# A fourth SBUF slot for the weight strips of layer t2, and the block order of layer t3 in a DLRM kernel

### Which function is being tuned?

```
fm = emb_table[arange(26)[None, :], cat_idx]          # 2048 x 26 x 128
h = relu(dense_x @ Wd1 + bd1)                         # 13 -> 512
h = relu(h @ Wd2 + bd2)                               # 512 -> 256
dense = relu(h @ Wdf + bdf)                           # 256 -> 128
Z = concatenate([fm, dense[:, None, :]], axis=1)      # 27 vectors a row
S = einsum('bie,bje->bij', Z, Z)
x = concatenate([S[:, iu, ju], dense], axis=-1)       # 351 pairs + 128
x = relu(x @ Wt1 + bt1)                               # 479 -> 1024   "t1"
x = relu(x @ Wt2 + bt2)                               # 1024 -> 1024  "t2"
x = relu(x @ Wt3 + bt3)                               # 1024 -> 512   "t3"
x = relu(x @ Wt4 + bt4)                               # 512 -> 256    "t4"
return sigmoid(x @ Wo + bo)                           # 256 -> 1
```

### What does the change do?

The SBUF that `raw` held is given to a fourth slot for strips of t2 (`wt2_fourth`) once the last raw piece is split. The plan of loads counts four slots from chunk 1 on; chunk 0 still uses three. SP gains one wait (for the last piece to be split) ahead of the waits that stand before the first load. t3 takes its blocks in the order of that chunk's t2 strips: 0 to 7 in even chunks, 7 to 0 in odd ones.

By the new plan there are 29 loads: strip 4 of chunk 1 goes to the empty fourth slot without waiting for PE, four more loads follow in chunk 1, and there are four in each later chunk. A load waits for the first of four resident strips, and three strips of t2 are run before PE asks for it.

```diff
-T2_SLOTS = 3
+
+T2_SLOTS, T2_KEPT = 3, 4
...
-    held, used, slot_of, loads = [None] * T2_SLOTS, [-1] * T2_SLOTS, {}, []
+    held, used, slot_of, loads = [None] * T2_KEPT, [-1] * T2_KEPT, {}, []
...
-                k = min(range(T2_SLOTS), key=lambda j: used[j])
+                k = min(range(T2_KEPT), key=lambda j: used[j])
...
-        raw = sb("raw", [P, RAWS, 1024])
+
+        with nc.sbuf_tensor("raw", [P, RAWS, 1024], F32) as raw:
+            pass
+        wt2_fourth = sb("wt2_fourth", [P, 2, 1024], F32R)
...
-        t2_bits = wt2[:].rearrange("p k a n -> p k (a n)").bitcast(F32)
-        t2_slots = [wt2[:, k].rearrange("p a (k n) -> p a k n", n=128) for k in range(T2_SLOTS)]
+        t2_whole = [wt2[:, k] for k in range(T2_SLOTS)] + [wt2_fourth[:]]
+        t2_bits = [one.rearrange("p a n -> p (a n)").bitcast(F32) for one in t2_whole]
+        t2_slots = [one.rearrange("p a (k n) -> p a k n", n=128) for one in t2_whole]
...
+            sp.wait_ge(low_w, len(PIECES))
             for k in range(T2_SLOTS):
                 sp.wait_ge(t2_out[k], 16 * len(range(k, 8, T2_SLOTS)))
...
                     src, _, blocks, strips, _ = LAYERS[step[2]]
                     layer, m = step[2], step[3]
+                    if layer == "t3":
+
+                        blocks = [blocks[k] for k in t2_order(step[1], "t2")]
                     given = blocks_in(step, src)
```

More of the change, by code:

```diff
@@ L307, in dlrm @@
         t2_out = [sem("t2_out%d" % k) for k in range(T2_SLOTS)]
-        t2_in = [sem("t2_in%d" % k) for k in range(T2_SLOTS)]
+        t2_in = [sem("t2_in%d" % k) for k in range(T2_KEPT)]
         gather_in = [[sem("gather_in%d_%d" % (k, n)) for n in range(len(FLIPS))] for k in range(SLOTS)]
@@ L452, in keep_t2 @@
                 sp.wait_ge(low_w, T2_FIRST + m + 1)
-                sp.dma_start(split_t2[m], t2_bits[:, m % T2_SLOTS]).then_inc(t2_out[m % T2_SLOTS], 16)
+                sp.dma_start(split_t2[m], t2_bits[m % T2_SLOTS]).then_inc(t2_out[m % T2_SLOTS], 16)
             for number in range(RAWS):
@@ L474, in _ @@
                     sp.wait_ge(acc_done, used + 1)
-                sp.dma_start(t2_bits[:, k], split_t2[m]).then_inc(t2_in[k], 16)
+                sp.dma_start(t2_bits[k], split_t2[m]).then_inc(t2_in[k], 16)
             sp.wait_ge(y_out, 16 * len(PARTS))
```

### What did one profiled run look like?

How to read it: one execution, slowest core, us unless ns; L and a number is a source line. 1 busy time by engine, 2 the same in 40 slices (tenths; PEclk the granted TensorE clock), 3 DMA queues, 4 the chain that set the end, 5 groups by cost and what they waited for, 6 DMA issues and landing times.

```text
span 629.9 us, 18067 instructions
## 1 busy us (share of the span) xinstructions
PE 571.2 (91%) x8112; PEld 538.4 (85%) x8112; DVE 211.7 (34%) x438; ACT 241.0 (38%) x506; POOL 403.5 (64%) x421
## 2 busy tenths in 40 slices
PE   0997279989798999999998999999999999999998
PEld 0775268989697899999998999999999999999987
DVE  6763434523341224231431234122423142214111
ACT  1774423534342334242432344243424343424222
POOL 6777777777777777777777777777777776000000
PEclk9999659989999999999998999999999999999999
DMA  6645637893349443774368433953386336500530
GB/s 126 165 108 107 181 55 250 283 351 55 56 84 292 118 57 54 216 225 55 53 158 284 55 56 53 310 133 56 52 251 190 57 53 189 201 3 2 190 145 0
DMA packets 36309, 83.93 MB, mean 133 GB/s; under 512 B 8086, under 2 KB 23966, under 8 KB 30678
## 3 DMA queue, kind: packets, MB, share of 16 engines
q0 software_dynamic: 13312, 27.29, 26.4%
q1 hardware_dynamic: 22360, 55.30, 25.1%
q10 hardware_dynamic: 562, 0.20, 0.2%
HBM read 74.37 MB, written 8.40 MB: 131 GB/s over the span
## 4 chain that ended last, share of the span: by engine, by line
PE 72%; POOL 13%; DMA 6%; issue 6%; DVE 2%; ACT 1%; DVEq 0%
PE acc L715 57%; POOL gathered L491 13%; PE bank L747 7%; PE unit L764 5%; DMA wt<-split_t 5%; PE acc L725 1%; PE unit L778 1%; DMA gathered<-table,row_of 1%; ACT h L626 1%; DVE h L553 0%; ACT acc L627 0%; DVE feats L572 0%; DVE feats L499 0%; DVE rows L572 0%; DVE feats L498 0%
## 5 line engine op out<-in xcount | busy, mean ns | idle before, releaser
L491 POOL DMA_INDIRECT gathered<-table,row_of x416 | 402.8, 968 | 129.6 <-issue 126.4
L715 PE MATMUL acc<-h,wt 128*128 128x256 f32 (+1 forms) x2568 | 344.7, 291 | 11.3 <-DVE h L553 5.1
L715 PEld LDWEIGHTS acc<-h,wt 128*128 128x128 f32 x2568 | 321.6, 193 | 19.5 <-DVE h L553 8.7
L626 ACT ACTIVATE h<-acc,bias 128x256 fp32r<-128x256 f32 (+1 forms) x104 | 51.1, 491 | 246.6 <-PE acc L715 246.6
L553 DVE TENSOR_TENSOR h<-acc,h 128x256 fp32r<-128x256 f32 (+1 forms) x104 | 46.3, 445 | 284.6 <-ACT acc L627 269.6
L715 PE MATMUL acc<-x,wt 126*128 126x256 f32 (+2 forms) x768 | 97.1, 286 | 1.5 <-DVE h L550 1.3
L715 PEld LDWEIGHTS acc<-x,wt 126*128 126x128 f32 (+2 forms) x768 | 94.0, 193 | 5.2 <-issue 3.1
L747 PE MATMUL bank<-eye,gathered 128*128 128x128 f32 x416 | 53.9, 280 | 11.7 <-ACT feats L659 7.9
L764 PE MATMUL unit<-feats 128*27 128x26 f32 x4096 | 52.0, 194 | 9.5 <-issue 7.2
L764 PEld LDWEIGHTS unit<-feats 128*27 128x27 f32 x4096 | 44.0, 107 | 19.3 <-issue 8.3
L659 ACT ACTIVATE feats<-bank 128x512 f32<-128x512 f32 (+1 forms) x56 | 55.9, 1094 | 9.8 <-PE bank L747 9.6
(11 more groups left out here) (44 smaller groups left out, 170.5 us busy)
## 6 DMA issues: line engine op xcount, KB each, us to landing
wt<-split_t SPq DMA_DIRECT2D x35, 1024.0 KB
raw<-w_t SPq DMA_DIRECT2D x17, 512.0 KB
split_t<-wt SPq DMA_DIRECT2D x8, 1024.0 KB, 10.9
gathered<-table,row_of POOLq DMA_INDIRECT x416, 3.4
raw<-w_d SPq DMA_DIRECT2D x1, 512.0 KB
feats<-xT SPq DMA_DIRECT2D x4, 104.0 KB
rows<-idx SPq DMA_DIRECT2D x1, 208.0 KB, 2.5
raw<-w_df SPq DMA_DIRECT2D x1, 128.0 KB
```

The lines of the kernel that those rows point to most:

```text
L491: nc.gpsimd.indirect_dma_start(gathered[:, t % SLOTS, c, :], None, table, bass.IndirectOffsetOnAxis(row_of[:, t, c:c + 1], 0)).then_inc(ga ...
L626: nc.scalar.activation(parts[0], source, ACT.Relu, bias=b)
L715: mm = nc.tensor.matmul(result, strip[0:height, a, k, :], given[0:height, b, k, :], start=(n == 0 and (a, b) == (0, 0)), stop=(n == len(bl ...
```

### How fast was the old version?

| | |
|---|---|
| three runs | 631.71, 631.34 and 623.70 us; median 631.34 us |
| the profiled execution | 631.94 us, of which 629.9 us are the span from the first to the last instruction |
| mean granted TensorE clock | 0.97 |
| PE busy | 571.2 us, 91% of the span, 8112 matmuls |
| POOL busy | 403.5 us, 64% |
| ACT, DVE busy | 241.0 us (38%), 211.7 us (34%) |
| data moved | HBM read 74.37 MB, written 8.40 MB |

### Did it help?

New time over old: 0.9903, so faster.

The changed kernel took 623.72 us (median of 20 runs, 617.63 to 627.13), the kernel before 629.27 us (median of 20, 623.70 to 635.91). The ratio is 0.9903 with a 95% interval of 0.988 to 0.9926: 6.1 us faster (4.7 to 7.5), clear of noise and within 2%. The prediction was 623.1 us in a range of 615.5 to 629.5 us. The profiled execution took 623.32 us, with a span of 621.5 us.

What follows compares the result with a forecast made beforehand. PE, busy 91% of the span, was taken as the bound, leaving its idle and low-clock time to gain. 3.40 + 3.31 + 1.49 = 8.2 us off the 631.34 us median gave 623.1 us, range 615.5 to 629.5 us.

Steps and rivals of the forecast that it cites:

- Part 1, the order: First t3 strips of chunks 1, 3, 5, 7: the new block order removes all waits for DVE, gaining 3.40 us.
- The cover that I named: In t3, the eighth block is asked for after 7/8 strip, 2.6 us, over the 1.46 us eviction wait.
- Part 2, the fourth slot: t2 loads in chunks 3, 4, 6, 7: all four waits (3.31 us) and a slow strip (1.49 us) go.
- the term of 4.80 us: Gain taken for the fourth slot in t2: 3.31 us of load waits plus 1.49 us of slow strip; bounds 0 to 4.80.
- Part 3: Chunk 1's early load, SP's added wait, six fewer loads: counted 0, bounded by -3.5 us; chunk 1's unexplained waits stay.
- The 29 loads and the granted clock of 1.00 through chunk 3's t2: Signs in the profile after that the fourth slot is right: 29 load issues, clock at 1.00 in chunk 3's t2.
- both things that the prediction named as showing it wrong: A new wait inside strips or pair steps; or runs differing by more than the change is worth.
- The loads stay late: Rival: t2 loads queue behind each other and gathers, leaving only the order's gain: 627.9 us, chance 0.12.
- The waits of chunk 1 go as well: Rival: unexplained PE waits in chunk 1's pair step and t2 strip vanish, up to 3.47 us more: 619.6 us, chance 0.18.
- New waits of that kind: Rival: new unexplained PE waits with slow strips; two give 630.3 us, three 633.9 us, a loss; chance 0.05.
- The gathers: Rival: POOL's last tile 7 gather binds at the transposes; PE can stand 1 to 3 us, some 622 us; chance 0.05.

Runs made afterwards that it cites:

- worst order: Changed kernel with t3's block order reversed in every chunk, so the block made last is asked for first: 627.01 us, ratio 0.9963 to the kernel before.
- late stores: Changed kernel with stores of t2 strips 5, 6 and 7 held until PE finished chunk 0's strip 6: 620.86, again 621.59 us; ratios 0.9876, 0.9855 to before.
- earlier pair steps: Changed kernel with chunk 1's flips at places 6, 7 and pair steps at 8, 8, 9, 9 instead of 10 to 13: 623.32 us, ratio 0.9889 to before.
- pair steps later: Changed kernel with chunk 0's four pair steps two strips later, places 14 to 17 for 12 to 15: 621.92 us, ratio 0.9902 to the kernel before.

### Why was the prediction right, and where it was off?

*The number.* That 623.72 us came so near to 623.1 us is in part luck. The kernel before was taken at 631.34 us, the median of three runs, and twenty gave 629.27; the gain was taken at 8.2 us and was 6.1. The two errors, both of some 2 us, cancel.

*Part 1, the order.* Right. Without the edit the waits are 0.36, 0.79, 0.55 to 0.79 and 1.45 or 1.46 us, with it none, in every execution. The cover that I named, a strip of 2.94 us with the late block at its end, held everywhere. Its worth in time is less sure than in waits: 1.8 us (-0.6 to 4.1) alone, and the worst order gave 3.8 to 4.6 us by the ratios where 7.2 were expected, and 7.2 to 7.6 us in the profiled spans.

*Part 2, the fourth slot.* Right in kind, too large in size. Of ten profiled executions with four slots and loads, one had a t2 strip that waited over 0.24 us for a load (0.31 us in chunk 1, with the late stores and the earlier pair steps). The step that was off is the term of 4.80 us, read from one execution. It holds 3.31 us of waits; two others had 2.0 and 1.7 us, in one chunk each. It also holds 1.49 us for a slow strip, which happened in one of three. And the time saved is partly given back. This table has the waits for loads beside those in t2 strips and pair steps of chunks 2 to 6 that nothing in the profile ended, those of 0.24 us or more added up:

| kernel | slots | for loads, us | unexplained, chunks 2 to 6, us |
|---|---|---|---|
| before, first and second execution | 3 | 3.3; 2.0 | 0.25; 0 |
| order alone | 3 | 1.7 | 0.4 |
| slot alone | 4 | 0 | 1.3 |
| changed, first and second execution | 4 | 0 | 0.8; 2.9 |
| pair steps later; earlier; both | 4 | 0 | 1.8; 1.1; 2.4 |
| worst order | 4 | 0 | 1.4 |
| late stores, first and second execution | 4 | 0 | 0; 0.4 |
| late stores and earlier pair steps | 4 | 0.3 | 0 |
| no loads | 3 | none issued | 0 |

The mean of the three executions with three slots is 2.4 us of waits for loads and 0.2 us of the other kind. With four slots and loads, ten executions, it is under 0.1 and 1.2 us. So of 2.4 us saved about 1.0 comes back as the other kind. That it is the same traffic is argued from chunk 1 and not shown for these chunks. (The 0.25 and 0.4 us of the kernels with three slots do not stand just behind a packet of instructions, so of that kind they had none of 0.24 us or more there.) By these means the gain is 3.4 us (part 1) + 2.4 - 1.0 us + 0.5 us (a slow strip of 1.49 us in one execution of three) = 5.3 us, inside the interval of 4.7 to 7.5 us where 8.2 is outside. With three executions against ten, the 1.0 us is an estimate. That the first two profiles differ by 8.6 us, nearer to my sum, is two single executions.

The slot does two things at once: it allows a load more time, and it makes six loads fewer. No run parted the two. The packets that end a load on q1 (16 of 4 bytes each, counted in order, which gives at least the time of the load) speak for the time: in each of the ten executions 3 to 13 of the 28 later loads were out for longer than the 7.5 us that three slots allowed, the longest for 9.6 us. With three slots it was 9 to 12 of 34. The loads are still about as slow; PE asks later.

*Part 3.* Right for the early load and SP's added wait: PE has no wait for strip 4 in chunk 1. SP issued that load at 141.78 us, right after the last store. The waits of chunk 1 stayed as predicted, 1.07 + 1.72 us where 1.06 + 2.41 were the earlier trace rows.

*The signs.* The 29 loads and the granted clock of 1.00 through chunk 3's t2 came as said. But both things that the prediction named as showing it wrong also came. A new wait stands in a t2 strip (0.76 us in chunk 5), and the runs of the changed kernel spread over 9.5 us, more than the 6.1 us that the change is worth. Twenty runs of each kernel settle the sign of the change all the same; what the draw of one execution decided is the size of part 2.

*The rivals.* "The loads stay late" is out: no such wait over 0.31 us in any execution with four slots, and 0.9953 (0.9917 to 0.9989) for the slot alone. "The waits of chunk 1 go as well" named the right cause, as the run without loads shows, and the wrong effect: four of the five loads of that burst are still there. The waits are for blocks of instructions, as its text had left unproven. "New waits of that kind" did occur, mostly one or two in an execution, and never enough for a loss. The gathers never became the bound; at the transposes of tile 7 (279.03 us after, 279.21 us before) PE had gained too little.

### What carries over to other kernels?

A wait that follows from the order of dependent steps was nearly the same in each execution (only one of them varied, 0.55 or 0.79 us) and can be summed from one profile; a wait for a transfer among other traffic is a draw, so take it from several executions, or expect less than the one that shows the most. More slots hide late data, not the traffic: if the same burst also carries something that can't be asked for earlier, part of the wait can return under another name, and a run without the transfers shows which waits hang on them. Where nothing in a profile ends a wait, count the instructions ahead of it in several executions and look at the queue of instructions: a wait that stands at the same count each time, just behind such a packet, is one for instructions. In this woven order the cheapest fix was to ask for the piece made last at the end; it adds no instruction.

### What did the runs show of the hardware?

TensorE waited for blocks of its own instructions. All 33 waits of 1 us or more that nothing in the profile ended (14 profiled executions, from 100 us on) ended 1.28 to 1.55 us after a 16 KB packet of the instruction queue had come in, and stood a multiple of 125.5 matmuls apart. The longest was 3.87 us.

Most came beside other DMA traffic: 229 GB/s on average over 24 us of chunk 1, where the run without loads has 56 GB/s and no such wait, and 395 GB/s in the 2 us around one in chunk 4. Where the steps of chunk 1 were not moved, one of 1.65 to 2.54 us came between 202 and 208 us in nine of ten profiled executions with loads.

But full DMA engines are not needed. Two pair steps back to back, 128 matmuls and as many weight loads, ran PE dry for 2.04 to 2.08 us in all three executions that had them there, at 47 GB/s and a DMA share of 0.35 in the one shown.

Behind idle times of 1.65 to 2.7 us in t2 strips the clock fell to 1.2 GHz in some executions (0.57 on average over the 4 us from 203 us on behind one of 1.65 us in the second execution of the kernel before, 0.60 behind one of 2.05 us) and not in others: it stayed at 1.00 behind 2.41 us in the first execution of that kernel, and behind 2.28 us in the second one with late stores.
